# Image 0's router and scatter inside the scan stage, its expert tiles beside image 1's attention, tile weights loaded by DMA

**Profile.** The page is one execution under the profiler, slowest core; times in us unless marked ns, Lnnn a source line. Parts: engine busy times, 40 slices in busy tenths (PEclk is TensorE's granted clock), DMA queues, the critical chain, the costliest instruction groups (busy, mean ns, idle before and its releaser), DMA issues.

```text
span 1092.6 us, 8788 instructions
## 1 busy us (share of the span) xinstructions
PE 862.2 (79%) x2435; PEld 404.6 (37%) x2435; DVE 920.1 (84%) x844; ACT 597.0 (55%) x970; POOL 876.9 (80%) x324
## 2 busy tenths in 40 slices
PE   5658988998898799889988988899887764008992
PEld 4213333433343243334333433333333334007992
DVE  6189999999999999999999999999999854605774
ACT  1465757584766657566757575665654333104551
POOL 3169999999999999999999999999999910372441
PEclk8879999999999999999999999999898886558996
DMA  3435456565565756564654526344543400012224
GB/s 86 168 145 192 151 191 170 217 168 197 161 234 169 211 194 164 193 182 193 173 201 148 197 114 230 131 179 182 208 192 126 124 1 1 25 51 54 64 62 130
DMA packets 58051, 163.31 MB, mean 149 GB/s; under 512 B 6548, under 2 KB 36644, under 8 KB 41620
## 3 DMA queue, kind: packets, MB, share of 16 engines
q1 hardware_dynamic: 55076, 158.03, 42.8%
q0 software_dynamic: 2272, 4.67, 1.3%
q10 hardware_dynamic: 656, 0.07, 0.0%
HBM read 147.00 MB, written 15.75 MB: 149 GB/s over the span
## 4 chain that ended last, share of the span: by engine, by line
DVE 36%; POOL 24%; issue 19%; PE 12%; ACT 6%; DMA 2%; DVEq 1%; SPq 0%; POOLq 0%; ACTq 0%
DVE ring L762 23%; POOL ring L434 13%; DVE ring L747 7%; POOL dt L411 3%; POOL ring L425 3%; PE da_ps L1177 3%; POOL slot_rows L477 3%; POOL u L414 3%; PE y_ps L1185 2%; PE work L1035 2%; ACT da_ps L590 1%; PE y_ps L1082 1%; ACT L537 1%; ACT L541 1%; ACT xi L537 1%
## 5 line engine op out<-in xcount | busy, mean ns | idle before, releaser
L434 POOL TENSOR_TENSOR ring<-ring,c_rep 128x2048 f32<-128x2048 f32 x128 | 577.0, 4531 | 27.1 <-DVE ring L762 27.0
L762 DVE TENSOR_TENSOR_SCAN ring<-da_ps,ring 128x1024 f32<-128x1024 f32 x256 | 570.5, 2269 | 5.3 <-ACT da_ps L590 5.3
L1082 PE MATMUL y_ps<-ring,ident 128*128 128x512 f32 x1024 | 485.6, 621 | 71.8 <-POOL ring L434 71.8
L590 ACT ACTIVATE da_ps<-dt,decay 128x512 f32<-128x512 f32 x512 | 330.1, 681 | 164.6 <-DVE ring L762 164.0
L1082 PEld LDWEIGHTS y_ps<-ring,ident 128*128 128x128 f32 x1024 | 197.3, 198 | 351.2 <-issue 233.2
L747 DVE TENSOR_TENSOR ring<-u_ps,b_rep 128x2048 f32<-128x2048 f32 x96 | 217.6, 2267 | 28.1 <-ACT u_ps L567 14.6
L1035 PE MATMUL work<-xpad,w_conv 128*128 128x512 f32 x256 | 128.2, 646 | 22.5 <-ACT xi L527 20.9
L425 POOL TENSOR_TENSOR ring<-u,b_rep 128x2048 f32<-128x2048 f32 x32 | 145.3, 4541 | 0.0
L672 ACT ACTIVATE ring<-da_ps,ring 128x128 f32<-128x128 f32 x156 | 44.6, 369 | 77.7 <-PE da_ps L1177 77.7
L1035 PEld LDWEIGHTS work<-xpad,w_conv 128*128 128x128 f32 x256 | 51.2, 205 | 95.8 <-issue 64.0
L483 POOL DMA_INDIRECT y_rows<-ring,idx_i x39 | 37.9, 973 | 54.2 <-DVE ring L956 53.7
(11 more groups left out here) (189 smaller groups left out, 656.9 us busy)
## 6 DMA issues: line engine op xcount, KB each, us to landing
b_rep<-bc_rows SPq DMA_DIRECT2D x64, 1024.0 KB, 4.8
c_rep<-bc_rows SPq DMA_DIRECT2D x64, 1024.0 KB, 4.8
slot_rows<-pad_row SPq DMA_DIRECT2D x8, 1096.5 KB, 12.0
ring<-slot_rows SPq DMA_DIRECT2D x39, 64.5 KB
xpad<-in_L_ffn_W_dram SPq DMA_DIRECT2D x1, 2048.0 KB, 11.2
c_rep<-y_rows SPq DMA_DIRECT2D x8, 256.0 KB, 5.1
bc_rows<-xdbl SPq DMA_DIRECT2D x16, 64.0 KB, 2.1
out_dram<-b_rep SPq DMA_DIRECT2D x4, 256.0 KB, 2.4
```

What stands on the lines that cost most here:

```text
L434: pool.tensor_tensor(ring[:, step % RING, :], ring[:, step % RING, :], c_rep[:, g, :], ALU.mult).then_inc(cmul_done, 1)
L590: act.activation(da_ps[:, CH * (2 * p + i):CH * (2 * p + i) + CH], dt[:, n % 2, d, :], ACT.Exp, scale=decay[:, place(n)[0], d, s:s + 1]).t ...
L762: dve.tensor_tensor_scan(h, a, h, 0.0, ALU.mult, ALU.add).then_inc(scan_done, 1)
L1082: ins = pe.matmul(y_ps[d][:, :], ident[:, :], ring[:, step % RING, CH * i:CH * i + CH], start=False, stop=(SG * g + i == S - 1))
```

**Starting point.**

| what | us |
|---|---|
| median of 3 runs | 1097.45 (1091.62 to 1099.16) |
| the profiled execution, its own time | 1094.59 |
| its span | 1092.6 |
| scans end on DVE | 870.9 |
| first expert tile turned by TensorE | 988.5 |
| last of the 39 expert tiles, output made | 1071.9 |
| DVE busy over the span | 920.1 (84%) |
| POOL busy over the span | 876.9 (80%) |
| a short DVE operation (128 x 8 to 128 x 16), busy; start to start in a linked chain | 0.17; 0.20 |
| the same for 128 x 128 | 0.29; 0.32 |
| one scatter on POOL, start to start | 1.26 |

**Computes.**

```python
def mamba(x, in_proj_w, conv_w, conv_b, x_proj_w, dt_w, dt_b, A_log, Dp, out_w):      # x: sequences of 32 tokens, 128 channels
    xi, z = jnp.split(x @ in_proj_w.T, 2, axis=-1)                                      # 256 channels each
    ...                                                                                 # xi: causal convolution of 4 taps
    xi = jax.nn.silu(...)
    dt, Bm, Cm = jnp.split(xi @ x_proj_w.T, [DT_RANK, DT_RANK + D_STATE], axis=-1)      # 8, 16, 16
    dt = jax.nn.softplus(dt @ dt_w.T + dt_b)
    dA, dBu = jnp.exp(dt[..., None] * A), (dt * xi)[..., None] * Bm[:, :, None, :]
    ...                                                                                 # h = dA_t * h + dBu_t; y_t = sum over 16 states of h * C_t
    return ((ys + xi * Dp) * jax.nn.silu(z)) @ out_w.T

x = x + fc(concat(mamba down the columns both ways, mamba along the rows both ways))    # of the group norm of x, (2, 32, 32, 128)
t = _to_tokens(x)                                                                       # (2, 1024, 128)
H = _ln_t(t)                                                                            # attention runs over the 2 images:
e = tanh(H @ fc_w.T + fc_b) @ score_w                                                   # image 0 attends to itself alone,
t = t + _causal_attend(H, e)                                                            # image 1 to both, per token
xt = _ln_t(t)
logits = xt @ Wr + br                                                                   # 8 experts
top_p, top_idx = jax.lax.top_k(jax.nn.softmax(logits), 2)
weights = top_p / top_p.sum(axis=-1, keepdims=True)
xe = layernorm(xt) * ln_g[e] + ln_b[e]
h = jax.nn.gelu(xe @ W1[e] + b1[e], approximate=False)                                  # 128 -> 512
y = h @ W2[e] + b2[e]                                                                   # 512 -> 128
out = t + (weights * y of the two chosen experts).sum()
```

**Change tried.** Everything behind the state space layer is split by image. Image 0 does not depend on image 1, and its own attention is the norm itself. Its turn, norms, router, slot numbers and tile table are done by short DVE operations between the scans of units 13 and 14 (square roots by shift, subtract and three Newton steps on DVE), its 16 scatters (8 token tiles, two choices) by POOL in steps 118 to 125. Each image has its own slots and 23 tiles, 46 in all. Image 0's tiles start when the scans are done; image 1's turn, norms, attention and router are laid between them, its scatters after the output of tile 18. A table of all expert weights, biases and scales is written to DRAM in units 1 to 3, and each tile loads its expert's 128 x 1158 floats (593 KB) from there to one of three buffers; DVE copies no weights. The softmax of the router and the expression for the two shares become a tanh of half the difference. Image 0's results are read back during image 1's tiles. The constants for sorting are made at the start.

```diff
...
-SPAN = T
-TILES = (2 * T + NE * (P - 1)) // P
+NI = B
+HT = NT // NI
+SPAN = P * HT
+GT = (2 * SPAN + NE * (P - 1)) // P
+TILES = NI * GT
 SLOT_ROWS = NE * SPAN + NE * P
 WROW = C + 1
+W_B1, W_LN, W_B2 = 2 * HID, 2 * HID + HB, 2 * HID + HB + 2
+WT = W_B2 + C
+YR = 8
+PAD_DMAS = 8
+BEST = 1e30
+SCATTER_AT = 19
...
+        w_at = held[:, 0:3 * WT].rearrange("p (k c) -> p k c", c=WT)
+        xs = held[:, 3 * WT:3 * WT + 4 * WROW].rearrange("p (k c) -> p k c", c=WROW)
+        xt_at = ring[:, 4, 0:3 * P].rearrange("p (k c) -> p k c", c=P)
+        y_at = ring[:, 4, 3 * P:3 * P + YR * C].rearrange("p (k c) -> p k c", c=C)
+        gel = ring[:, 5, 0:2 * HID].rearrange("p (r h c) -> p r h c", r=2, c=P)
...
+                if n == 1:
+                    sp.dma_start(w_tab[:, :, 0:HID], W1).then_inc(s_table, 16)
+                if n == 2:
+                    for hb in range(HB):
+                        sp.dma_start(w_tab[:, :, HID + C * hb:HID + C * hb + C], W2[:, P * hb:P * hb + P, :]).then_inc(s_table, 16)
+                if n == 3:
+                    sp.dma_start(w_tab[:, :, W_B2:WT], b2.unsqueeze(1).to_broadcast([NE, P, C])).then_inc(s_table, 16)
+                    sp.wait_ge(shift_made, 3)
+                    sp.dma_start(w_tab[:, :, W_B1:W_B2].rearrange("e p k -> p e k"), expert_cols).then_inc(s_table, 16)
...
+            sp.dma_start(t_of[1], x_image[1]).then_inc(s_again[1], 16)
             sp.wait_ge(sum_done, STEPS - 4)
-            sp.dma_start(w2_sb, W2.rearrange("e (b p) c -> p (e b) c", p=P)).then_inc(s_w2, 16)
-            sp.wait_ge(tiles_known, 2)
-            sp.wait_ge(s_scatter, 16 * 2 * NT)
+            sp.wait_ge(s_table, 16 * 7)
             for k in range(TILES):
-                at = sp.value_load(tab_i[0:1, 1, k:k + 1], min_val=0, max_val=SLOT_ROWS - P)
+                g, i = k // GT, k % GT
+                if i == 0:
+                    sp.wait_ge(tiles_known[g], 1)
+                expert = sp.value_load(tab_i[0:1, g, 0, i:i + 1], min_val=0, max_val=NE - 1)
+                wait(sp, y_ready, k - 2)
+                sp.dma_start(w_at[:, k % 3, :], w_tab[bass.ds(expert, 1), :, :].rearrange("a p c -> (a p) c")
+                             ).then_inc(s_w_at[k % 3], 16)
+                if i == 0:
+                    sp.wait_ge(s_scatter[g], 16 * 2 * HT)
+                row = sp.value_load(tab_i[0:1, g, 1, i:i + 1], min_val=0, max_val=SLOT_ROWS - P)
                 wait(sp, x_turned, k - 3)
                 wait(sp, dest_read, k - 3)
-                sp.dma_start(xs[:, k % 4, :], slots[bass.ds(at, P), :]).then_inc(s_xs[k % 4], 16)
...
+                sp.dma_start(xs[:, k % 4, :], slots[g][bass.ds(row, P), :]).then_inc(s_xs[k % 4], 16)
+                if k == GT + 6:
+                    sp.wait_ge(cmul_done, STEPS)
+                    results_back(0, GT)
+                if k == TILES - 3:
+                    sp.wait_ge(final, 2 * HT)
+                    sp.dma_start(out_image[0], t_of[0]).then_inc(s_out, 16)
+            results_back(1, TILES)
...
+            def scatter(g, i):
+                c, n = i // HT, i % HT
+                if c and n % 4 == 0:
+                    pool.wait_ge(xn_copied[g], n // 4 + 1)
+                pool.indirect_dma_start(
+                    slots[g][:, :], bass.IndirectOffsetOnAxis(ap=slot_i[:, g, HT * c + n:HT * c + n + 1], axis=0),
+                    rows[g][c][:, n, :], None).then_inc(s_scatter[g], 16)
...
+                if step == 8 * 14 + 6:
+                    scatter_ready(0)
+                if 8 * 14 + 6 <= step < 8 * 15 + 6:
+                    for i in range(2):
+                        scatter(0, 2 * (step - 8 * 14 - 6) + i)
+            pool.wait_ge(scan_done, 2 * STEPS)
+            dest_columns(1)
             for k in range(TILES):
+                if k == SCATTER_AT:
+                    scatter_ready(1)
+                    for i in range(2 * HT):
+                        scatter(1, i)
                 pool.wait_ge(dest_read, k + 1)
                 pool.wait_ge(y_ready, k + 1)
                 pool.indirect_dma_start(
-                    y_rows[:, :], bass.IndirectOffsetOnAxis(ap=idx_i[:, k % 8:k % 8 + 1], axis=0),
-                    y_at[:, k % 4, :], None).then_inc(s_y[k % 4], 16)
+                    y_rows[:, :], bass.IndirectOffsetOnAxis(ap=idx_i[:, k % (2 * YR):k % (2 * YR) + 1], axis=0),
+                    y_at[:, k % YR, :], None).then_inc(s_y[k % YR], 16)
...
+            def gelu(k):
                 act.wait_ge(h_ps, k + 1)
-                act.wait_ge(w_ready, 3 * (k + 1))
+                act.wait_ge(s_w_at[k % 3], 16 * (k // 3 + 1))
                 wait(act, o_ps, k - 1)
                 for hb in range(HB):
                     act.activation(gel[:, k % 2, hb, :], bank[k % 2][:, P * hb:P * hb + P], ACT.Gelu,
-                                   bias=b1_at[:, k % 3, hb:hb + 1]).then_inc(h_act, 1)
+                                   bias=w_at[:, k % 3, W_B1 + hb:W_B1 + hb + 1]).then_inc(h_act, 1)
...
+            for k in range(TILES):
+                gelu(k)
+                if k == 0:
+                    act.wait_ge(bu_dve, dve_made(STEPS - 1))
+                    act.wait_ge(norm_known[0], 2)
+                    first_norm(0, range(HT))
+                if k == 1:
+                    empty_out(UNITS - 1)
+                if k == 2:
...
+            def root(y, z, x):
+                yi = y.bitcast(I32)
+                link(dve.tensor_scalar(yi, x.bitcast(I32), 1, None, ALU.logical_shift_right))
+                link(dve.tensor_scalar(yi, yi, -1.0, float(0x5F3759DF), ALU.mult, ALU.add))
+                for _ in range(3):
+                    link(dve.tensor_tensor(z, y, y, ALU.mult))
+                    link(dve.scalar_tensor_tensor(z, z, -0.5, x, ALU.mult, ALU.mult))
+                    link(dve.scalar_tensor_tensor(y, z, 1.5, y, ALU.add, ALU.mult))
...
+            def route(g, psum, empty, value):
+                v = small[g]
+                by_ne = "p (e n) -> p n e"
+                view, full = lg.rearrange(by_ne, e=NE), [P, HT, NE]
+                dve.tensor_tensor(view, psum[:, 0:EN].rearrange("p (n e) -> p n e", e=NE),
+                                  v["sq"].unsqueeze(2).to_broadcast(full), ALU.mult).then_inc(empty, 1)
+                dve.wait_ge(empty, value)
+                link(dve.tensor_tensor(view, view, br_sb[:, :].unsqueeze(1).to_broadcast(full), ALU.add))
+                for c, pick in enumerate((first, second)):
+                    largest = best[:, HT * c:HT * c + HT]
+                    link(dve.tensor_reduce(largest, view, AX.X, ALU.max))
+                    link(dve.tensor_tensor(eq.rearrange(by_ne, e=NE), view, largest.unsqueeze(2).to_broadcast(full), ALU.is_equal))
+                    link(dve.tensor_tensor(mark, eq, key, ALU.mult))
+                    link(dve.tensor_reduce(top, mark.rearrange(by_ne, e=NE), AX.X, ALU.max))
+                    link(dve.tensor_tensor(pick.rearrange(by_ne, e=NE), mark.rearrange(by_ne, e=NE),
+                                           top.unsqueeze(2).to_broadcast(full), ALU.is_equal))
+                    if c == 0:
+                        link(dve.scalar_tensor_tensor(lg, pick, -BEST, lg, ALU.mult, ALU.add))
+                link(dve.tensor_tensor(chosen, first, second, ALU.add))
+                link(dve.tensor_tensor_scan(run, run_mask, chosen, 0.0, ALU.mult, ALU.add))
+                dve.tensor_tensor(earlier, run, chosen, ALU.subtract).then_inc(chosen_known[g], 1)
+                dve.tensor_tensor(v["gap"], best[:, 0:HT], best[:, HT:2 * HT], ALU.subtract).then_inc(gap_known[g], 1)
...
+            def slot_numbers(g, psum, empty, value):
+                link(dve.tensor_tensor(slot_of, psum[:, 0:EN], base_e, ALU.add))
+                dve.tensor_copy(total, psum[:, EN:EN + NE]).then_inc(empty, 1)
+                dve.wait_ge(empty, value)
+                for c, pick in enumerate((first, second)):
+                    dve.tensor_tensor(of_choice[:, EN * c:EN * c + EN], pick, slot_of, ALU.mult).then_inc(dve_step, 1)
+                link_all(2)
+                link(dve.tensor_reduce(slot_f.rearrange("p (c n) -> p c n", c=2),
+                                       of_choice.rearrange("p (c e n) -> p c n e", c=2, e=NE), AX.X, ALU.add))
+                dve.tensor_copy(slot_i[:, g, :], slot_f).then_inc(slots_known[g], 1)
...
+                        add_x(0, 0, work[:, :], fill, FILL["t", 0, 0], emptied)
+                    if (n, j) == (13, 3):
+                        add_x(0, 1, work[:, :], fill, FILL["t", 0, 1], emptied)
+                        stats(0, range(HT))
+                    if (n, j) == (13, 4):
+                        first_norm(0)
+                        grown(0)
+                        second_norm(0, small[0]["var"])
+                    if (n, j) == (14, 3):
+                        dve.wait_ge(fill, FILL["logit", 0, 0])
+                        dve.wait_ge(sort_const, 11)
```

(162 more changed lines are left out.)

653 lines of the change are left out of this document (334 added, 319 removed).

**Estimate beforehand.** DVE and POOL together were taken to bound the kernel up to 875.7 us; 33 us of added scan work, 147 for 46 tiles, 18 of stalls and 16 of reading back gave 1090 us, range 1054 to 1124.

**Outcome.** The edit cost 25.6% of the run time.

The changed kernel takes 1379.53 us (median of 4 runs, 1376.89 to 1379.69) against 1098.17: 1.256 times the time before, interval 1.252 to 1.259, so 281 us slower. The forecast was 1090 with a range from 1054 to 1124. The stages are those of the profiled executions; "first expert tile" is the start of TensorE's turn of tile 0, and the tile stage ends with the last tile's output.

What follows compares the result with a forecast made beforehand.

Steps and rivals of the forecast that it cites:

- The pace of a tile: Expert tiles: two tiles cost one weight load, expand, reduce and add, 6.4 us, so 3.2 us per tile, 147 us for 46.
- the landing of the weights: Expert tiles: each tile's 593 KB load was to land in about 3.5 us, 3.9 with SyncE's issue.
- the forecast's loop of two tiles: Expert tiles: load 3.9 with issue, expand 1.16, reduce about 1.0 and add 0.3, together 6.4 us for two tiles.
- The strongest way to a slower end: Expert tiles: loads land in 4.5 us, TensorE's clock falls; 3.7 us per tile, 23 us more in all, ending at 1113.
- Image 0's work in the scan: Scan: short DVE operations add about 19 us and POOL's scatters 14, so the first tile starts near 909.
- The count of DVE operations: Scan: about 80 short operations for image 0, at 0.2 to 0.3 us plus two of 0.65, about 19 us.
- Taking the norms, router and scatter off the path: Between scan and first expert tile: nearly all of the serial 113 us was to leave the path.
- The reading back of image 1's results: After the last tile: only image 1's results come back, 16 us.
- Image 1's work between the tiles: Tile stage: most fits in the tiles' waits; image 1's route and 16 scatters do not, adding 18 us.

**Why the prediction was wrong.**

**The main cause.** The change made the kernel 281 us slower because every expert tile costs a complete round through a load, where before tiles overlapped. The tile stage went from 86 to 415 us, 46 tiles whose outputs came 8.95 us apart instead of 39 at 2.07. Two orders close that round, and a third closes the next one as soon as the first is open. SyncE issues the row load of tile k behind the weight load of tile k, and that one waits for the output of tile k-3, as there are three weight buffers. TensorE turns the rows of tile k+2 ahead of expand k+1 and reduce k in its queue. DVE's output of tile k-2 stands behind its first work on tile k, which needs that tile's scales out of the weight load. By the first two, the output of tile k needs the rows of tile k+2, which need the output of tile k-1: 1.3 us until SyncE has issued both loads, 2.9 landing, 0.5 turn, 1.7 expand, 0.9 to 1.7 reduce, 0.3 add. What shows it: with only the row load issued ahead of the wait, the kernel took 1222.3 us and a tile 5.49; with DVE's output ahead of its next input as well, 1197.4 and 4.90; with six weight buffers as well, 1140.3 and 3.70, of which the undisturbed tiles took 2.75. TensorE's order was not changed in any run; its part rests on the order of the code and on the rows of waits, by which TensorE stood idle 213 us ahead of the turn and almost never ahead of expand or reduce. The bytes are not the cause: with one eighth of the weights loaded and the orders kept, it took 1332.8, only the 1.07 us per tile by which the row load landed sooner. Nor is the clock: TensorE was granted 0.60 of its full clock on average (mostly the lower of its two levels, 1.2 and 2.4 GHz), 44% busy, in the tiles of the changed kernel, and 1.00, 78% busy, when the same matmuls came at 2.75 us each. The lower clock lengthens the round (expand 1.71 us against 1.16, reduce 1.72 against 0.91, 1.4 of the 8.5 us at most), but 1.00 came back when only the waiting was taken away.

**The pace of a tile, forecast 3.2 us: this is the step that failed.** The forecast saw that the weight load waits for the output three tiles earlier and that expand stands ahead of reduce, and from that took one load for two tiles. It followed the weights only. It did not ask where the row load stands in SyncE's queue, nor how far ahead TensorE turns rows, nor that DVE's first work now reads the loaded scales. The first two together tie a tile to the output of the tile just before it, and so does the third by itself. The parts were off by less: the landing of the weights was reckoned at 3.5 us and measured 3.8, expand at 1.16 and measured 1.71, reduce at about 1.0 and measured up to 1.72. With the measured parts the forecast's loop of two tiles would give 4.0 us per tile (3.8 + 0.4 for SyncE, 1.7, 1.7 and 0.3, halved; an estimate); the other 5 are the loop. 46 tiles at 3.2 and 18 us of stalls were 165 us; the stage took 415, which is 250 of the 285 us between forecast and span.

**The strongest way to a slower end, forecast as 3.7 us per tile** by a landing of 4.5 us and the lower clock: the clock did fall, to 0.60, the landing stayed at 3.8, and both were counted within the wrong loop. It gave 1113, and the measured time lay far outside even that.

**Image 0's work in the scan, forecast +33 us, measured +64.6.** The count of DVE operations was right (about 80; there are 84), but they were busy 37.6 us instead of 19. Six of them took 21.5 us, which would have been about 1.2 at the 0.17 to 0.28 that such operations take otherwise. From the timelines of the changed kernel, DVE and POOL:

```profile
759.11 0.17 DVE L926 TENSOR_SCALAR sort<-sort 128x8 int32<-128x8 int32 x1
759.32 4.39 DVE L927 TENSOR_SCALAR sort<-sort 128x8 int32<-128x8 int32 x1
763.74 4.44 DVE L929 TENSOR_TENSOR sort<-sort 128x8 f32<-128x8 f32 x1
768.21 0.17 DVE L930 SCALAR_TENSOR_TENSOR sort<-sort 128x8 f32<-128x8 f32 x1
```

```profile
759.16 4.52 POOL L507 TENSOR_TENSOR ring<-ring,c_rep 128x2048 f32<-128x2048 f32 x1 [6.20 <-DVE ring L892]
763.62 4.53 POOL L498 TENSOR_TENSOR ring<-u,b_rep 128x2048 f32<-128x2048 f32 x1
```

Two short operations each end with a POOL multiply and then the chain runs at 0.2 us again. That this is a wait for POOL was shown in the kernel before: 72 short multiplies added between its scans cost 112 us with both inputs in SBUF (1209.4 against 1096.9) and 17 with one input in PSUM (1113.6). This wait is the second thing that the forecast had wrong, a term that it put at nothing: it priced the operations as if DVE were alone. The rest of the +64.6: 13 us of idle time on DVE more than before in this stretch (16.8 against 3.6), the longest before DVE's multiply of a unit's finished sums by its gate, waiting for TensorE to make them, 5.17 at 742.5 and 4.84 at 855.0; together DVE's last scan ends 52.8 us later. POOL's end is a further 11.8 us later, for its 16 scatters, where 14 us were forecast. For the first of these waits TensorE's timeline shows a part, 3.8 us at most of the 5.2: its next product, which stands ahead of the sums in its queue, had to wait until DVE had emptied image 0's first turn (L912).

```profile
728.78 2.08 PE L1203 MATMUL work<-xpad,w_z 128*128 128x512 f32 x2 [3.82 <-DVE w_conv L912]
```

What this order costs in all was not tried alone.

**Taking the norms, router and scatter off the path: right.** 111.8 us between scan and first tile became 2.7. The reading back of image 1's results, forecast at 16 us, took 16.6.

**Image 1's work between the tiles, forecast 18 us of stalls.** In the changed kernel much of it hides in the rounds of 8.5 us, apart from a few longer distances, 18.2 us between the outputs of tiles 20 and 21 and 15.2 between 9 and 10 the longest. With six buffers it comes out: 46 tiles at 2.75 us are 127 us, the stage takes 178. Of these 51 us, 28 are at the router and the scatters, where 18 had been forecast for both. So with all three changes the design is at 1140 us, still 40 above the kernel before: the scan has grown by 65 us, the tiles take 92 us more, and the 109 us taken off the path do not pay for both. The output of tile 21 still waits there for image 1's 16 scatters, 23.8 us after that of tile 20, because TensorE turns tile 23 first.

**What to carry to other kernels.**

When a load is made to wait for a buffer, write down for every queue what stands behind that wait, and follow each of them (here the row load, the turn two tiles ahead, the output add) back to the event it waits for; each closed round gives its length divided by the number of tiles it spans, the largest of these is the pace, and one instruction in the wrong place of a queue turns a span of two into one. A row "waited for" that names the previous tile's output, with all engines under half busy, is the sign of such a round. And before small work is put between the operations of a full stage, look at what its neighbours occupy: its price there need not be its price alone.

**What the runs showed of the hardware.**

A DVE multiply of 128 x 8 with both inputs in SBUF took up to 4.43 us beside POOL's 4.5 us multiplies and 0.166 us otherwise; with one input in PSUM none of 72 took over 0.167. The long multiplies of the scan, which read one operand from PSUM, keep their 2.27 us beside POOL (L877, 2268 ns mean). This is the rule of the Trainium skill, "SBUF — State Buffer", section "Who interferes with whom": DVE and GpSimd share a port pair as an exclusive lock, a DVE instruction with two SBUF inputs contends with a GpSimd instruction that reads SBUF, and one with at most one such input, outside the 2-port modes, does not. The two runs agree with it. It also names copies, casts and scalar operations as able to take the pair, under conditions on their operands; in the changed kernel's scan a cast (L998, 1.92 us instead of 0.18) and a scalar operation from SBUF to SBUF (L927, 4.39) waited, while three reductions beside POOL's multiplies took 0.22, 0.27 and 0.39 us.

A row load of 64.5 KB landed in 1.9 us with 67 KB ahead of it in SyncE's queue and in 3.0 with 579 KB ahead: part of the price of the weight load was paid by the small load behind it. The weight load itself fell from 3.8 to 1.9 us for one eighth of the bytes. The Trainium skill, "DMA: Bandwidth & Descriptors", section "Anatomy of one DMA — SWDGE (gpsimd) path", has a fixed part of about 2.0 us per DMA beside the part for bytes, for DMAs that GpSimd issues. The loads here were issued by SyncE, another path; their 1.9 us for 67 KB is near it, but no run here separates a fixed part.
